# State-space part of the second layer: the second slot starts half a sequence after the first

**Profiler page.** One profiled execution on the slowest core, in us unless ns is written; L12 is line 12 of the kernel. 1 busy time (PEld: TensorE's weight loads), 2 busy tenths in 40 slices (PEclk: granted clock), 3 DMA queues, 4 the chain that ended last, 5 costly groups with the idle time before them and its releaser, 6 DMA issues. The chain is left out here.

```text
span 10754.1 us, 230083 instructions
## 1 busy us (share of the span) xinstructions
PE 8971.1 (83%) x100055; PEld 6474.4 (60%) x100055; DVE 8436.9 (78%) x11449; ACT 4719.5 (44%) x8947; POOL 3865.2 (36%) x1555
## 2 busy tenths in 40 slices
PE   5665687899999999999999488888888888879967
PEld 3443232366666666666666377777777777746525
DVE  4558767888778888877878499999999999877532
ACT  4431223355555555555555244444444444412232
POOL 0000000122222222222322188888888888700000
PEclk8775787899999999999999799999999999889977
DMA  0000000111111111111111000000000000134400
GB/s 10 1 3 0 4 0 0 34 25 27 37 27 39 25 27 38 25 39 26 27 28 24 18 1 1 1 1 1 1 1 1 1 1 1 22 81 95 84 4 10
DMA packets 160385, 213.15 MB, mean 20 GB/s; under 512 B 52283, under 2 KB 76745, under 8 KB 158540
## 3 DMA queue, kind: packets, MB, share of 16 engines
q1 hardware_dynamic: 159372, 198.42, 7.9%
HBM read 100.77 MB, written 3.15 MB: 10 GB/s over the span
## 5 line engine op out<-in xcount | busy, mean ns | idle before, releaser
L1634 POOL TENSOR_TENSOR E<-K,X 128x2048 f32<-128x2048 f32 (+9 forms) x768 | 2722.5, 3575 | 664.4 <-DVE EV L1667 345.6
L1323 POOL TENSOR_TENSOR B<-raw,rot 128x512 f32<-128x512 f32 x768 | 1138.6, 1505 | 2821.6 <-DVE raw L1361 2821.6
L1618 ACT ACTIVATE E<-E 128x512 f32<-128x512 f32 (+63 forms) x4096 | 1354.9, 407 | 1681.9 <-DVE E L1658 1681.9
L1557 PE MATMUL ps<-ident,E 128*128 128x128 f32 (+15 forms) x10240 | 1375.6, 290 | 449.7 <-ACT E L1618 448.3
L1557 PEld LDWEIGHTS ps<-ident,E 128*128 128x128 f32 (+15 forms) x10240 | 1182.0, 138 | 552.3 <-ACT E L1618 510.1
L1658 DVE TENSOR_TENSOR E<-E,ps 128x2048 f32<-128x2048 f32 (+9 forms) x768 | 1315.3, 1713 | 6.5 <-POOL E L1634 6.5
L1667 DVE TENSOR_TENSOR EV<-E,ps 128x2048 f32<-128x2048 f32 (+9 forms) x768 | 1305.6, 1700 | 0.0
L1557 PE MATMUL ps<-ident,EV 128*128 128x128 f32 (+15 forms) x10240 | 1293.4, 279 | 0.0
L1557 PEld LDWEIGHTS ps<-ident,EV 128*128 128x128 f32 (+15 forms) x10240 | 1149.2, 134 | 31.6
L108 PE MATMUL ps<-qkv,xsT 128*128 128x512 f32 (+1 forms) x3072 | 1115.7, 607 | 55.4 <-ACT kT L1287 42.0
L113 PE MATMUL ps<-ident,E 128*128 128x128 f32 x4352 | 635.6, 297 | 244.0 <-DVE E L424 196.9
(11 more groups left out here) (389 smaller groups left out, 14703.4 us busy)
## 6 DMA issues: line engine op xcount, KB each, us to landing
V<-V SPq DMA_DIRECT2D x1440, 64.0 KB, 2.3
spread<-l2f_rows SPq DMA_DIRECT2D x128, 512.0 KB, 8.8
qkv<-in_L_ffn_Wqkv SPq DMA_DIRECT2D x6, 1536.0 KB
wo<-in_L_ffn_Wo SPq DMA_DIRECT2D x6, 512.0 KB
rot<-in_rotary SPq DMA_DIRECT2D x24, 128.0 KB
wo<-in_L_attn_Wo SPq DMA_DIRECT2D x128, 4.0 KB
wd<-in_L_ffn_w_down SPq DMA_DIRECT2D x2, 1024.0 KB, 16.0
out<-x SPq DMA_DIRECT2D x1, 2048.0 KB
```

What stands on the lines that cost most here:

```text
L1323: i_ = e.tensor_tensor(sl["B"][:, j, :, o:o + 32], sl["raw"][:, j, :, i:i + 32], w["rot"][:, 2 + j, t, o:o + 32].unsqueeze(1).to_broadcast ...
L1557: i = c.pe.matmul(c.ps[0:r, sl["bank"] + bank, q:q + P], by_key(buf, nk, n)[:, k, q:q + r], c.ident[:, :], start=k0 + k == 0 and q == 0, s ...
L1618: i = e.activation(E[:, k, 0:seen(k0 + k)], E[:, k, 0:seen(k0 + k)], ACT.Exp)
L1634: e.tensor_tensor(E, keys.unsqueeze(2).to_broadcast(shape), bound.unsqueeze(1).to_broadcast(shape), ALU.subtract).then_inc(differences)
```

**Old kernel.**

| what | value |
|---|---|
| time, median of 3 | 10747.3 us |
| profiled execution: its own time / its span | 10755.3 / 10754.1 us |
| mean granted TensorE clock | 0.907 |
| TensorE busy | 8971.1 us (83%) |
| VectorE busy | 8436.9 us (78%) |
| ScalarE busy | 4719.5 us (44%) |
| GpSimd busy | 3865.2 us (36%) |
| first and last product of the loop (L807) | start at 1202.4 and 1997.6 us |
| L807 product, L814 scan, 128 each | 1214 and 2274 ns, median |

**Computes.**

```python
def _L1_attn_ref(x, in_proj_w, conv_w, ...):     # 8 sequences, Din = 256, N = 16, R = 8
    residual = x
    xn = layer_norm(x, ln_g, ln_b)
    u, z = split(xn @ in_proj_w)
    u = silu(depthwise_causal_conv(u, conv_w, conv_b))      # 4 taps
    dt, Bm, Cm = split(u @ x_proj_w)                        # 8, 16 and 16 columns
    delta = softplus(dt @ dt_proj_w + dt_proj_b)
    # for each of N states: h = exp(delta*A) * h + delta*B*u along the tokens
    # y = sum over the states of h * C, plus u * D
    ...
```

**Change tried.** The list of steps of a sequence gets empty places, and two steps are split: "rates" (the projection to delta) out of "delta", and "ready" (VectorE's part of softplus, and du) out of "softplus". The gate comes one place after the last outputs and the add two places after the projection. A sequence has 70 places then, and the second slot starts 35 places late, so each slot's end and preparation stand among the other's states. The first decay of a sequence moves from the softplus step to the first inputs step. The waits count by the new steps. No instruction of the computation is added or dropped.

```diff
@@ -688,14 +688,18 @@
         c.barrier()
 
 
+
         def steps(s):
             for b in range(s, NB, 2):
-                yield from ((n, b) for n in ("conv", "delta", "softplus"))
+                for step in ("conv", None, None, None, None, "delta", None, "rates", None, "softplus", None, None, None, None, "ready", None, None):
+                    yield step and (step, b)
                 for n in range(N):
                     yield from ((m, (b, n)) for m in ("inputs", "scan", "outputs"))
-                yield from ((n, b) for n in ("gate", "out", "add"))
-
-        order = rounds([list(steps(s)) for s in range(2)], (0, 0))
+                for step in (None, "gate", "out", None, None, "add"):
+                    yield step and (step, b)
+
+        programs = [list(steps(s)) for s in range(2)]
+        order = [step for step in rounds(programs, (0, len(programs[0]) // (NB // 2) // 2)) if step]
         nth = ordinals(order)
         conv, conv_ev, xp_mm, xp_ev, dt_mm, dt_ev, sp_act, ready, b_there, c_there, decayed, dB_there, scanned, outputs, summed, gated, out_mm, added = (
             c.sem("l1m_" + n) for n in ("conv", "conv_ev", "xp_mm", "xp_ev", "dt_mm", "dt_ev", "sp_act", "ready", "b_there", "c_there",
@@ -726,6 +730,7 @@
                     for a in range(CH):
                         i = mm(c, c.ps[0:R + 2 * N, bk, :], w_x[:, a, :], u[:, a, :], a == 0, a == CH - 1)
                     i.then_inc(xp_mm)
+                elif name == "rates":
                     e.wait_ge(xp_ev, nth["delta", b])
                     for a in range(CH):
                         i = mm(c, c.ps[:, bk + 2 + a, :], w_dt[:, a * P:(a + 1) * P], sl["dbc"][0:R, :])
@@ -733,7 +738,7 @@
                 elif name == "softplus":
                     for a in range(CH):
                         mm(c, c.ps[:, bk + a, :], diag[:, a, :], u[:, a, :], True, False)
-                    e.wait_ge(dt_ev, nth["delta", b])
+                    e.wait_ge(dt_ev, nth["rates", b])
                     broadcast(sl, 2, R).then_inc(b_there)
                     broadcast(sl, 3, R + N).then_inc(c_there)
                 elif name == "scan" and n + 1 < N:
@@ -754,9 +759,10 @@
                     i.then_inc(out_mm)
 
 
+        a_order = [b if m == "inputs" else (b[0], b[1] + 1) for m, b in order if m == "inputs" and b[1] == 0 or m == "scan" and b[1] + 1 < N]
         b_order = [(b, 0) if m == "softplus" else (b[0], b[1] + 1) for m, b in order if m == "softplus" or m == "scan" and b[1] + 1 < N]
         c_order = [(b, 0) if m == "softplus" else (b[0], b[1] + 1) for m, b in order if m == "softplus" or m == "outputs" and b[1] + 1 < N]
-        nth_b, nth_c = ({it: k + 1 for k, it in enumerate(o)} for o in (b_order, c_order))
+        nth_a, nth_b, nth_c = ({it: k + 1 for k, it in enumerate(o)} for o in (a_order, b_order, c_order))
 
         def act(e):
             def decays(sl, n):
@@ -776,14 +782,16 @@
                 elif name == "delta":
                     e.wait_ge(xp_mm, nth["delta", b])
                     e.activation(sl["dbc"][:, :], c.ps[0:R + 2 * N, bk, :], ACT.Copy).then_inc(xp_ev)
-                    e.wait_ge(dt_mm, nth["delta", b])
+                elif name == "rates":
+                    e.wait_ge(dt_mm, nth["rates", b])
                     for a in range(CH):
                         i = e.activation(delta[:, a, :], c.ps[:, bk + 2 + a, :], ACT.Identity, bias=dtb[:, a:a + 1])
                     i.then_inc(dt_ev)
                 elif name == "softplus":
-                    e.wait_ge(dt_ev, nth["delta", b])
+                    e.wait_ge(dt_ev, nth["rates", b])
                     softplus_act(c, e, delta[:, :, :], sl["du"][:, :, :], sl["h"][0][:, :, :]).then_inc(sp_act)
-                    e.wait_ge(ready, nth["softplus", b])
+                elif name == "inputs" and n == 0:
+                    e.wait_ge(ready, nth["ready", b])
                     decays(sl, 0)
                 elif name == "scan" and n + 1 < N:
                     if n:
@@ -795,19 +803,19 @@
                 b, n = it if isinstance(it, tuple) else (it, None)
                 sl = slots[b % 2]
                 bk, u, delta, du = sl["bank"], sl["u"], sl["delta"], sl["du"]
-                if name == "softplus":
+                if name == "ready":
                     e.wait_ge(sp_act, nth["softplus", b])
                     softplus_dve(c, e, delta[:, :, :], du[:, :, :], sl["h"][0][:, :, :], sl["h"][1][:, :, :], sl["dB"][0][:, :, :]).then_inc(own.up())
                     e.wait_ge(own.sem, own.n)
                     e.tensor_tensor(du[:, :, :], delta[:, :, :], u[:, :, :], ALU.mult).then_inc(ready)
                 elif name == "inputs":
                     if n == 0:
-                        e.wait_ge(ready, nth["softplus", b])
+                        e.wait_ge(ready, nth["ready", b])
                     e.wait_ge(b_there, nth_b[b, n])
                     e.tensor_tensor(sl["dB"][n % 2][:, :, :], du[:, :, :], c.ps[:, bk + 2, :].unsqueeze(1).to_broadcast([P, CH, SEQ]), ALU.mult).then_inc(dB_there)
                 elif name == "scan":
                     h = sl["h"][n % 2]
-                    e.wait_ge(decayed, nth_b[b, n])
+                    e.wait_ge(decayed, nth_a[b, n])
                     e.wait_ge(dB_there, kth(b, n))
                     if n >= 2:
                         e.wait_ge(summed, nth["outputs", (b, n - 2)])
```

**After the run.** About level: a run takes 0.42% more time than it did.

The changed kernel takes 10789.91 us (median of 5, 10783.91 to 10797.78) against 10747.3: ratio 1.0042, 95% interval 1.0031 to 1.0053. It is 43 us slower by the medians, 45 by the ratio. The profiled execution has a span of 10796.5 us. (A sequence has 71 places, not 70 as told above: 17, 48 and 6. The delay is 35.)

A forecast was written before the change was run, and what follows sets the result against it. Per sequence, TensorE's 74 us, or 89 at clock 0.83, stood against VectorE's 84. VectorE work 676, first preparation 24, seven stalls 147, partnerless operations 16 and end 3 gave 866 against 879: 10735 us, range 10690 to 10785.

The forecast's parts named there:

- Idle between loops: Between 16-state loops, 68.1 us with only 25.94 of VectorE work: 42 us idle, four times; seven of eight preparations hidden if unhindered.
- the forecast's own stalls: VectorE stalls when one slot prepares under the other's loop: about 21 us per preparation.
- the convolution was put at 9 to 14 us: Stall per preparation from convolution taps and gate matmuls queued as one block ahead of the other slot's broadcast.
- skip matmuls and broadcasts: Stall per preparation for the skip matmuls and broadcasts of softplus: 5 us.
- the rest at 2 to 4: Remaining stalls per preparation, beyond convolution, skip matmuls and broadcasts: 2 to 4 us.
- the first preparation: The preparation not hidden under another loop: 24 us; 32.77 is idle before softplus where two share it.
- The sum: Changed part of the kernel: VectorE work, first preparation, seven stalled preparations, partnerless operations and end make 866 us against 879.
- VectorE's work 676: VectorE's work in the changed part, counted as 676 us of the 866.
- seven of 21: Seven preparations under the other slot's loop, each stalling 21 us: 147 us.
- 16 for operations without a partner: Dependent operations without the other slot's work beside them: some 16 us.
- The 879 us: Time of the same part in the kernel before, against which the forecast set its 866 us.
- The way to slower: Convolution mostly at half clock, 9 us become 18, 27 us stall per preparation; sum 908, kernel 10776 us; slower had 0.25.

**Why the prediction was wrong.**

The forecast was 10735 us, 10690 to 10785, most likely a little faster. Measured: 10790, slower by 0.42%, outside the range. I had given that side a chance of 0.25. Times of the stage below are from the first convolution to the last add of the part that was changed; it takes 876.5 us in the kernel before and 916.5 in the changed one.

**The main cause.** The delay puts one slot's preparation among the other's states, and there it holds the in-order queues of TensorE and ScalarE. With the delay set to 0 and all else as changed, the kernel takes 10688.4 us, ratio 0.9957; with the delay 1.0042. The delay costs 0.85%, 91 us. The largest piece that the trace shows is the convolution, ten matmuls in one block and ScalarE's SiLU and table load behind them: seven times VectorE waits 7.55 us for the other slot's broadcast and then 2.58 us for its decay, 71 us in all. With the convolution cut into five pieces, the SiLU a step of its own and the delay kept, the kernel runs at 0.9987, 0.55% or 59 us less. With the same cut and no delay it runs at 0.9954, no faster than whole (each ratio is good to 0.17%), so the cut helps because there is another slot to let through. Not all of the 59 us is at the convolution: in the traces the waits there fall from 71 to some 47 us, and the rest of the gain lies mostly in the preparation's later waits. The later steps also moved by one or two places and the granted clock rose (0.83 in the stage instead of 0.80); how much of the rest either gave is open. The cut took no work off TensorE, so the amount of its work alone doesn't explain the loss; but since the clock rose with the cut, a share of it isn't excluded.

What the cut leaves of the cost, 0.33% or 35 us, is in part VectorE's busy time: 690.5 us in the stage with delay and cut, 673.5 and 674.3 without delay (convolution whole and cut). A state without a partner comes every 4.8 us and two together every 8.88 us, 4.44 each. VectorE's idle time doesn't settle the rest: 173 us with delay and cut, 161 and 175 without delay.

VectorE's timeline in the changed kernel, a state alone and then two together:

```profile
1176.83 1.22 DVE L815 TENSOR_TENSOR dB<-du,ps 128x1024 f32<-128x1024 f32 x1
1178.20 2.29 DVE L822 TENSOR_TENSOR_SCAN h<-dA,dB 128x1024 f32<-128x1024 f32 x1
1180.52 1.22 DVE L827 TENSOR_TENSOR h<-h,ps 128x1024 f32<-128x1024 f32 x1
1181.66 1.21 DVE L815 TENSOR_TENSOR dB<-du,ps 128x1024 f32<-128x1024 f32 x1
...
1273.64 2.34 DVE L815 TENSOR_TENSOR dB<-du,ps 128x1024 f32<-128x1024 f32 x2
1275.90 4.46 DVE L822 TENSOR_TENSOR_SCAN h<-dA,dB 128x1024 f32<-128x1024 f32 x2
1280.28 2.33 DVE L827 TENSOR_TENSOR h<-h,ps 128x1024 f32<-128x1024 f32 x2
1282.52 2.35 DVE L815 TENSOR_TENSOR dB<-du,ps 128x1024 f32<-128x1024 f32 x2
```

Two slots in step let VectorE's instructions of one slot cover the small gap between dependent ones of the other. By the order of the steps the delay takes that away for about half of the states.

**Idle between loops.** The forecast read 42 us idle on VectorE at each of four pairs of preparations as the thing to be hidden. Right as a number, but per sequence it is 21, and the forecast's own stalls were 21 per preparation. They were right as well: the convolution was put at 9 to 14 us and measured 10.13, skip matmuls and broadcasts at 5 and measured 6.0, the rest at 2 to 4 and measured 6.1, the whole preparation 21 and measured 22.2. These terms already said that hiding gains nothing: 24 for the first preparation and 147 for the seven others are 171 us, and in the kernel before VectorE idles 43.8 us in the stage for its first pair and 42 for each of three more, 170.

**The sum, the step that failed.** It was: VectorE's work 676, first preparation 24, seven of 21, 16 for operations without a partner, end 3; 866 us, against 916.5 measured. It had no term for waits for broadcasts within the 16-state loops. In the changed kernel these are 25.5 us, the largest of the terms that were off: 18 in the first and the last states, where one slot runs alone and TensorE is granted 0.64 and 0.75, and 7.5 in the middle where both run. The forecast knew the wait, 2.08 us for a broadcast in a loop of the kernel before, and then summed VectorE's work as if it ran without any. The 879 us that it was held against contained 25.9 us of such waits; with them the forecast would have been a loss of some 13 us, not a gain, before any size was off. (The 879 also ran on 2.6 us past the last add.) The other terms by the trace: the work with its small gaps is 700 and not 692; the first preparation is 28.5, at a granted clock of 0.76; the seven are 155.5 and not 147; the end is 6.5. 8 + 4.5 + 8.5 + 3.5 + 25.5 is 50 us.

**The baseline.** The forecast took the idle time of 42 us per pair as given by the work. Part of it was only order: ScalarE's first decay stood before the second slot's softplus, and VectorE waited 5.89 us for that at each pair, 23.6 us. The same split of steps that the change needs for the delay makes the kernel 46 us faster without it (ratio 0.9957). The forecast put the split at nothing. Where it had a gain of 13 us, the runs have 46 us gained by the split and 91 lost by the delay.

**The way to slower.** I named the convolution at half clock, 27 us per preparation, 10776 us. It did not happen: all seven take 7.03 us for the taps, full clock. The loss is made of the terms above.

**Clock.** The traces show a granted clock of 0.80 in the stage before and after, so as a mean the clock is no part of the difference between these two. It is lower at the two ends of the changed kernel's stage, 0.64 and 0.75, where one slot runs alone. In other kernels it differed: 0.83 with the convolution cut, and 0.64, with the stage 35 us longer, where half of the states' sum matmuls were left out.

Of in-order queues the Trainium skill says, in "PSUM — Partial Sum Buffer", section "Engine vs sequencer instructions", that ScalarE's and VectorE's queues are strictly first in, first out and that matmuls start and complete in program order. The trace agrees: a broadcast of the other slot whose bank was free from 1544.9 us on starts at 1554.95, behind the convolution, and ScalarE's decays for that slot start at 1558.55, behind the SiLU that waited for the same convolution.

Of table loads the Trainium skill says, in "ScalarE: Activation LUTs", section "What ACT_TABLE_LOAD costs", 1283 ns and a drain of about 1380 ns more. The trace has the load, 1.28 us, but not the drain: the load begins at 1557.25, 0.02 us after the activation before it has ended, and the decay follows at 1558.55. Here the measurement decides: 1.3 us for a switch.

**What to carry to other kernels.**

Before moving a serial stretch of one slot under the other's loop, compare what it costs per item now, shared between slots in step, with the stalls that its steps make in each in-order queue; here 21 us against 22, so there was nothing to gain. Compare like with like: if the measured time contains waits within the loop, the sum must have them too. If the stretch is moved, cut its steps to pieces that fit between two handoffs of the other slot. Splitting a step where an engine waits for an answer, so that the other slot's work is queued before the wait, may be worth more than the shift, and it can be tried by itself.

**What the runs showed of the hardware.**

Taking work off TensorE did not make it faster. With two of four sum matmuls per state left out of the changed kernel (and so half of its channels without the states' sum), the granted clock in the stage fell from 0.80 to 0.64, TensorE's busy time rose from 775.0 to 795.8 us and the stage from 916.5 to 951.6 us. This is one execution of one kernel; it says that a matmul taken out of a loop like this one isn't always time taken out.
